# Four runs of phases for each field, and each field's picked rows added by TensorE

**Profile.** How to read it: one execution, slowest core, us unless ns; L and a number is a source line. 1 busy time by engine, 2 the same in 40 slices (tenths; PEclk the granted TensorE clock), 3 DMA queues, 4 the chain that set the end, 5 groups by cost and what they waited for, 6 DMA issues and landing times.

```text
span 359.9 us, 5317 instructions
## 1 busy us (share of the span) xinstructions
PE 345.7 (96%) x1865; PEld 233.8 (65%) x1865; DVE 249.2 (69%) x494; ACT 264.8 (74%) x216; POOL 255.6 (71%) x270
## 2 busy tenths in 40 slices
PE   7759998999999999999999999999999999999996
PEld 3427755776677677756766776676677677757762
DVE  8866648546975796496769757846975796487623
ACT  3647956897789488859866884997798588859812
POOL 7777777777777777777777777777777777777200
PEclk9878998999999999999999999999999999999998
DMA  8897889659637933983496389449636943323100
GB/s 211 154 328 214 146 151 309 201 80 330 169 26 157 336 85 27 283 272 26 101 344 138 25 193 317 75 69 299 210 25 128 352 101 55 26 26 27 14 0 1
DMA packets 67255, 54.26 MB, mean 151 GB/s; under 512 B 19994, under 2 KB 63130, under 8 KB 67230
## 3 DMA queue, kind: packets, MB, share of 16 engines
q1 hardware_dynamic: 54860, 44.81, 39.3%
q0 software_dynamic: 8192, 8.40, 21.8%
q10 hardware_dynamic: 4178, 0.72, 1.1%
HBM read 53.74 MB, written 0.17 MB: 150 GB/s over the span
## 4 chain that ended last, share of the span: by engine, by line
PE 90%; SPq 4%; DMA 2%; ACT 1%; issue 1%; DVE 1%; ACTq 0%
PE looked_ps L876 64%; PE projected_ps L857 16%; PE hidden_ps L909 4%; DMA table_end<-in_L_rec_tables 2%; SPq L318 2%; PE looked_ps L888 2%; PE projected_ps L851 2%; PE hidden_ps L947 1%; SPq L365 1%; PE projected_ps L898 1%; ACT onehot L450 1%; PE hidden_ps L940 0%; DVE tableT L668 0%; SPq L331 0%; PE hidden_ps L930 0%
## 5 line engine op out<-in xcount | busy, mean ns | idle before, releaser
L422 POOL DMA_INDIRECT emb<-in_L_rec_tables,row_index x256 | 252.3, 986 | 78.9 <-issue 77.1
L450 ACT ACTIVATE onehot<-key,bias 128x2048 fp32r<-128x2048 int16 (+1 forms) x123 | 235.7, 1955 | 28.0 <-PE looked_ps L876 23.5
L876 PE MATMUL looked_ps<-onehot,parts 128*128 128x512 f32 x960 | 244.4, 406 | 2.6 <-DVE parts L695 2.3
L876 PEld LDWEIGHTS looked_ps<-onehot,parts 128*128 128x128 f32 x960 | 176.7, 191 | 63.9 <-issue 18.3
L668 DVE STREAM_TRANSPOSE tableT<-table 128x1024 f32<-128x1024 f32 x60 | 74.2, 1237 | 3.6 <-DMA table_end<-in_L_rec_tables 3.4
L857 PE MATMUL projected_ps<-tableT,w_bd 128*64 128x256 f32 x480 | 66.8, 400 | 5.2 <-DVE tableT L668 5.2
L674 DVE STREAM_TRANSPOSE own<-projected_ps 128x256 f32<-128x256 f32 x60 | 25.9, 432 | 57.0 <-PE projected_ps L857 56.5
L471 ACT ACTIVATE parts<-diff 128x256 fp32r<-128x256 f32 x60 | 24.6, 410 | 46.7 <-DVE diff L682 46.6
L857 PEld LDWEIGHTS projected_ps<-tableT,w_bd 128*64 128x64 f32 x480 | 29.7, 138 | 36.9 <-issue 23.0
L695 DVE TENSOR_TENSOR parts<-diff,parts 128x256 fp32r<-128x256 f32 x60 | 24.7, 412 | 9.8 <-ACT parts L471 9.7
L706 DVE SCALAR_TENSOR_TENSOR picked<-h_bc,part_f,looked_ps 128x512 f32<-128x512 f16 x36 | 24.5, 741 | 5.3 <-PE looked_ps L888 5.2
(11 more groups left out here) (106 smaller groups left out, 70.7 us busy)
## 6 DMA issues: line engine op xcount, KB each, us to landing
table<-in_L_rec_tables SPq DMA_DIRECT2D x9, 3072.0 KB
h_bc<-digits_dram SPq DMA_DIRECT2D x10, 512.0 KB, 4.6
emb<-in_L_rec_tables,row_index POOLq DMA_INDIRECT x256, 3.9
row_bc<-digits_dram SPq DMA_DIRECT2D x8, 512.0 KB
e_bc<-digits_dram SPq DMA_DIRECT2D x20, 128.0 KB, 5.4
table<-in_L_rec_tables SPq DMA_DIRECT2D x1, 1536.0 KB
table<-in_L_rec_tables SPq DMA_DIRECT2D x1, 1024.0 KB, 8.1
table<-in_L_rec_tables SPq DMA_DIRECT2D x1, 512.0 KB
```

Source lines behind the costliest of these rows:

```text
L422: pool.indirect_dma_start(out=emb[:, tg % BUFFERS, f, t4 * D:(t4 + 1) * D], out_offset=None, in_=rows_v, in_offset=bass.IndirectOffsetOnAx ...
L450: act.activation(onehot[:, (s * WHOLE + g) % SLOTS, cols], key[:, s % 2, cols], ACT.Sigmoid, bias=bias[:, g:g + 1], scale=-STEEP).then_inc ...
L876: last = pe.matmul(looked_ps[q][:, :], parts[:, m % PART_SLOTS, part, k * P:(k + 1) * P], onehot[:, (s * WHOLE + g) % SLOTS, q * BANK:(q + ...
```

**Timings so far.**

| | before |
|---|---|
| median of the runs | 360.32 us (360.12 to 363.11) |
| profiled execution: its own time, its span | 361.83 us, 359.9 us |
| granted TensorE clock, mean | 0.978 |
| busy, of the whole span: TensorE, VectorE, ScalarE, GpSimd | 345.7, 249.2, 264.8, 255.6 us |
| busy between 207 and 240 us (33 us): the same four | 33.00, 23.91, 26.24, 25.08 us |
| granted clock from 8 to 42, 42 to 75, 75 to 340 us | 0.85, 0.95, 1.00 |
| VectorE's sums of picked rows | 32, 20.6 us |
| TensorE's 960 look-up matmuls, 480 records of projections | 244.4, 66.8 us |

**Reference program.**

```python
# B, F, D, DENSE, CARD = 2048, 26, 64, 13, 12500; H_BOT, H_TOP = 8, 16; all float32
def reference(dense_x, sparse_x, tables, w1, b1, w2, b2, tw1, tb1, tw2, tb2):
    dense_out = relu(dense_x @ w1 + b1) @ w2 + b2                        # [B, 64]
    emb = vmap(lambda t, idx: t[idx], in_axes=(0, 1), out_axes=1)(tables, sparse_x)   # [B, 26, 64]
    interaction = concatenate([emb.reshape(B, 26 * 64), dense_out], axis=1)
    logits = relu(interaction @ tw1 + tb1) @ tw2 + tb2                   # [B, 1]
    return sigmoid(logits)
```

**Patch.** The seven phases of a field are put into four runs, of 1, 2, 2 and 2 phases. TensorE projects all phases of the next run ahead of a run's look-ups; VectorE turns the tables two runs ahead (three buffers in place of two), and there are four slots of parts in place of three. Each of fields 0 to 8 is now added to `hidden_ps` by TensorE with four matmuls, on the two sides in turn, in the second run of the field after it (in the fourth of the last field); VectorE's sums are gone, and its picks come at the start of the next field's first run. The chunks are dealt out by run: 24 of the 32 in the loop (before: 28) and eight held (before: four). At the start the digits of fields 1 to 9 are made inside the first run, no longer ahead of it, and some of them share the memory of `first_picked`. At the end the two sides are summed before the last three held chunks, and the output is made in parts of three quarters and one quarter in place of two halves.

```diff
@@ -47,6 +48,7 @@
     UNITS = QS * H_TOP
     LAST_TG = TGS - 1
     SIDES = 2
+    ENDING = 3
 
     LOOKED_UP = 10
     GATHERED = F - LOOKED_UP
@@ -73,10 +75,9 @@
     HALF = P // HALVES
     BANKS_HALF = BANKS // HALVES
     ORDER = [half * BANKS_HALF + k for k in range(BANKS_HALF) for half in range(HALVES)]
-    LEAD = 2
-    PART_SLOTS = LEAD + 1
+    PART_SLOTS = 4
     SLOTS = 3
-    TURNED_TABLES = 2
+    TURNED_TABLES = 3
     STEEP = 1024.0
     SPACE = 16
     KEY, NONE, HH, E1, DIGITS = 0, 1, 2, 3, 4
@@ -85,24 +86,32 @@
 
 
 
-    DENSE_PHASE = 3
-    SIDE_CLOSED = PHASES - 2
-    FIRST_PHASE, PHASE, LAST_PHASE, ADD, ISSUED, GATHER, LANDS = 13.0, 4.95, 1.8, 0.43, 5.0, 1.276, 4.5
-    chunks_of_phase, taken, time = [], 0, FIRST_PHASE
-    for m in range(PHASES):
-        s, i = divmod(m, FIELD_PHASES)
+    FIELD_RUNS = [[0], [1, 2], [3, 4], [5, 6]]
+    RUNS = [[s * FIELD_PHASES + i for i in run] for s in range(LOOKED_UP) for run in FIELD_RUNS]
+    BEGIN, MIDDLE, KEYS, END = range(len(FIELD_RUNS))
+    assert PAIRED == 6 and max(len(run) for run in RUNS) <= TURNED_TABLES
+
+
+
+    DENSE_RUN = 2
+    SIDE_CLOSED = len(RUNS) - 1
+    FIRST_RUN, RUN_TIMES, ADD, ISSUED, GATHER, LANDS = 16.0, (5.5, 9.15, 8.9, 5.2), 0.43, 5.2, 1.285, 4.5
+    FEW, MANY = (0, 1, 2, 1), (1, 3, 3, 0)
+    chunks_of_run, taken, time = [], 0, FIRST_RUN
+    for r in range(len(RUNS)):
+        s, i = divmod(r, len(FIELD_RUNS))
         here = []
-        while taken < len(CHUNKS) and DENSE_PHASE + 3 < m < SIDE_CLOSED and 0 < i < PAIRED and                 len(here) < (2 if s == LOOKED_UP - 1 else 1):
+        while taken < len(CHUNKS) and DENSE_RUN + 2 < r < SIDE_CLOSED and \
+                len(here) < (MANY if s == LOOKED_UP - 1 else FEW)[i]:
             tg, pair = CHUNKS[taken]
             last_gather = (tg * T4 + T4 - 1) * GATHERED + PAIRS[pair][-1] + 1
             if time < ISSUED + GATHER * last_gather + LANDS:
                 break
             here.append(taken)
             taken += 1
-        chunks_of_phase.append(here)
-        time += (PHASE if i < PAIRED else LAST_PHASE) + ADD * len(here)
+        chunks_of_run.append(here)
+        time += RUN_TIMES[i] + ADD * len(here)
     HELD = range(taken, len(CHUNKS))
-    HELD_TURNED = [HELD[0:2], HELD[2:TURNED]]
 
 
     def step_of(whole):
...
@@ -185,11 +193,8 @@
 
         local_wrap, local_wrapped = (of_digits(n).rearrange("p s t -> p t s") for n in range(2))
         h_whole, h_apart, h_moved = (of_digits(n) for n in range(2, 5))
-        blk_q1, run_h, q0_h, above, groups_above = (of_digits(n).bitcast(i32) for n in range(5, 10))
-        local = sb("local", [P, LOOKED_UP, TILES], i32)
-        key_digit = sb("key_digit", [P, LOOKED_UP, TILES], i32)
-        beyond = sb("beyond", [P, LOOKED_UP, TILES])
-        digit_i = sb("digit_i", [P, DIGITS, LOOKED_UP, TILES], i32)
+        beyond = of_digits(10)
+        blk_q1, run_h, q0_h, above, groups_above, key_digit = (of_digits(n).bitcast(i32) for n in (5, 6, 7, 8, 9, 11))
         digits = sb("digits", [P, LOOKED_UP, DIGITS, TILES], f16)
         digitsT = sb("digitsT", [P, 2, LOOKED_UP * SUB], f16)
         e_bc = sb("e_bc", [P, BANKS_HALF * BANK], f16)
@@ -211,15 +216,19 @@
         diff = sb("diff", [P, 2, PAIR * P])
         parts = sb("parts", [P, PART_SLOTS, 2, PAIR * P], f32r)
         onehot = sb("onehot", [P, SLOTS, B], f32r)
-        picked_sum = sb("picked_sum", [P, B])
-
-        dense_sb = picked_sum[:, 0:TILES * SUB].rearrange("p (t k) -> p t k", k=SUB)
-
-
-
-        second_side, both_sides, active = (picked_sum[0:UNITS, n * BANK:(n + 1) * BANK] for n in range(3))
-        result = picked_sum[0:QS, 3 * BANK:4 * BANK]
-        held_second = both_sides[:, LAST_TG * P:BANK]
+        first_picked = sb("first_picked", [P, B])
+
+        dense_sb = first_picked[:, 0:TILES * SUB].rearrange("p (t k) -> p t k", k=SUB)
+        sparse_sb = first_picked[:, TILES * SUB:TILES * (SUB + F)].bitcast(i32)
+        made_of_digits = first_picked[:, TILES * (SUB + F):TILES * (SUB + F + (1 + DIGITS) * LOOKED_UP)].bitcast(i32)
+        local = made_of_digits[:, 0:LOOKED_UP * TILES].rearrange("p (s t) -> p s t", t=TILES)
+        digit_i = made_of_digits[:, LOOKED_UP * TILES:].rearrange("p (k s t) -> p k s t", k=DIGITS, t=TILES)
+
+
+
+        second_side, both_sides, active = (first_picked[0:UNITS, n * BANK:(n + 1) * BANK] for n in range(3))
+        result = first_picked[0:QS, 3 * BANK:4 * BANK]
+        held_second = second_side[:, LAST_TG * P:BANK]
 
         hidden_ps = pb("hidden_ps")
         dense_ps = pb("dense_ps")
@@ -227,7 +236,7 @@
         projected_ps = [pb(f"projected_ps{k}") for k in range(2)]
         held_ps = projected_ps[(PHASES - 2) % 2]
         logits_ps = [dense_ps, looked_ps[0]]
-        END_COLS = [slice(0, BANK // 2), slice(BANK // 2, BANK)]
+        END_COLS = [slice(0, LAST_TG * P), slice(LAST_TG * P, BANK)]
 
         sparse_loaded = sem("sparse_loaded")
         first_loaded = sem("first_loaded")
...
@@ -300,12 +309,8 @@
         EARLY = (2, 6)
         TABLE_LOADS = 3
         RUN_UP = 15
-        STORE_PHASES = (0, 2)
-        ROWS_PHASE = 1
-        SUM_PHASES = (0, 1)
-        LAST_COLUMNS_PHASE = 2
-        KEY_PHASES = (3, 4)
-        FIRST_KEY_PHASES = (4, 5)
+        STORE_RUNS = (0, 1)
+        ROWS_RUN = 1
         DENSE_WEIGHTS = 4 + 4 + 4
         HEAD_WEIGHTS = QS + 1
 
@@ -479,37 +484,39 @@
                 columns_of(0, slice(q * BANK, (q + 1) * BANK), first_columns if n < BANKS - 1 else onehot_ready)
                 if n == 1:
                     high(0)
-            make_onehot(1)
-            high(1)
-            for m in range(PHASES):
-
-                s, i = divmod(m, FIELD_PHASES)
-                first = s * WHOLE + PAIR * (i + 1)
-                made = [first + k for k in range(PAIR)] if i < PAIRED and first < LOOKED_UP * WHOLE else []
-                if made:
-                    make_onehot(made[0])
-                if m + LEAD < PHASES:
-                    high(m + LEAD)
-                for w in made[1:]:
-                    make_onehot(w)
-                if m in STORE_PHASES:
-                    k = STORE_PHASES.index(m)
+            for w in range(1, SLOTS):
+                make_onehot(w)
+            for r, run in enumerate(RUNS):
+
+                made = [w + SLOTS for m in run if m % FIELD_PHASES < PAIRED for w in range(pairs(m) * PAIR - PAIR, pairs(m) * PAIR)
+                        if w + SLOTS < LOOKED_UP * WHOLE]
+                nexts = RUNS[r + 1] if r + 1 < len(RUNS) else []
+                for k in range(max(len(made), len(nexts))):
+                    if k < len(made):
+                        make_onehot(made[k])
+                    if k < len(nexts):
+                        high(nexts[k])
+                    if r == ROWS_RUN and k == 1:
+                        act.wait_ge(digits_stored[0], DMA)
+                        load_digits(act, 1, 0, row_bc[:, :, :].bitcast(f16), rows_loaded)
+                if r in STORE_RUNS:
+                    k = STORE_RUNS.index(r)
                     act.wait_ge(digits_turned, k + 1)
                     act.dma_start(digits_dram.rearrange("s k (p j) -> p s k j", p=P)[:, :, k, :],
                                   digitsT[:, k, :].rearrange("p (s j) -> p s j", j=SUB)).then_inc(digits_stored[k], DMA)
-                if m == ROWS_PHASE:
-                    act.wait_ge(digits_stored[0], DMA)
-                    load_digits(act, 1, 0, row_bc[:, :, :].bitcast(f16), rows_loaded)
-                if m == DENSE_PHASE + 2:
+                if r == DENSE_RUN + 1:
                     act.wait_ge(bottom_in_psum, 1)
                     act.activation(bottomT[:, :], dense_ps[0:QS * H_BOT, :], ACT.Relu, bias=b1_sb[:, 0:1])\
                        .then_inc(bottom_ready, 1)
-                if m == SIDE_CLOSED + 1:
+                if r == SIDE_CLOSED:
                     act.wait_ge(second_closed, 1)
                     act.activation(second_side[:, :], hidden_ps[UNITS:SIDES * UNITS, :], ACT.Copy).then_inc(second_taken, 1)
 
             def active_units(n):
-                act.wait_ge(sides_summed, n + 1)
+                if n == 0:
+                    act.wait_ge(sides_summed, 1)
+                else:
+                    act.wait_ge(held_summed, 2)
                 act.activation(active[:, END_COLS[n]], both_sides[:, END_COLS[n]], ACT.Relu).then_inc(active_ready, 1)
 
             def results(n):
@@ -519,12 +526,13 @@
                                logits_ps[n][0:QS, :].rearrange("p (g t j) -> p g t j", t=T4, g=TGS)[:, tgs, :, :],
                                ACT.Sigmoid, bias=tb2_sb[:, 0:1]).then_inc(result_ready, 1)
 
-            act.wait_ge(chunk_added, len(CHUNKS))
-            act.activation(held_second[:, :], held_ps[UNITS:SIDES * UNITS, 0:P], ACT.Copy).then_inc(held_taken, 1)
             act.wait_ge(head_weights, fill(HEAD_WEIGHTS))
             active_units(0)
+            results(0)
```

(167 more changed lines are left out.)

**After the run.** The kernel now needs 0.81% more time.

The changed kernel takes 364.74 us (median of 11 runs, 362.42 to 366.44), the kernel before, in runs beside it, 361.78 us (also eleven, 360.12 to 363.53; the 360.32 of the table above is the median of three). The ratio is 1.0081 with an interval of 1.0051 to 1.0111: slower by 0.8%.

A forecast was written before the change was run, and what follows sets the result against it. From the third field on TensorE was taken to bound the kernel. 360.3 + 14.5 (additions) - 10 (joinings) - 3 (waits for picks) + 1.5 (start) + 0.6 (end) = 363.9; stated as 363.5 us, range 354 to 370.

The forecast's parts named there:

- An addition: Picked rows go through TensorE for nine fields: eight more additions of four banks, 1.8 us each, cost 14.5 us.
- Joinings: Fewer changes between look-ups and projections: three joinings in each of ten fields, 0.25 to 0.5 us each, save 10 us likeliest.
- The strongest way to the other side: Each joining saves 0.7 us, so 21 us in place of 10, about 353 us; faster by over 1% had 0.25.
- Waits for the picks: A field's first look-ups wait for VectorE's picks; two projections ahead hide that, 0.3 us for each field, 3 us saved.
- The sums are free: VectorE's 32 sums, 20.6 us, are not on the path, so their removal pays nothing by itself.
- The start: At the start phase 1's low parts stand behind another turn and whole runs wait for VectorE: 1.5 us lost.
- The end: Four more held chunks leave the loop, 2.1 us less; more turns and additions behind the last pick, 2.7 more: 0.6 us.

The follow-up runs named there:

- the additions alone: Kernel before with its seven phases, VectorE's sums gone, each field's picked rows added by TensorE in the next field's third phase: 375.03 us, ratio 1.0375.
- the kernel with four held chunks: Changed kernel with four chunks held to the end in place of eight, the new order of the end kept: 367.76 us, ratio 1.0164.

**Why the prediction was right, and where a step missed.**

The forecast was 363.5 us with a range of 354 to 370, 0.9% more than before; measured were 364.74 us, a ratio of 1.0081. The largest single chance, 0.48, had been given to slower by over 1%, where the time did not fall; it fell within 1%, which had 0.27.

**Main cause.** TensorE is the bound and its list is serial, so eight more additions of a field's picked rows cost their full length, about 1.8 us each, 14 in all. Joining seven phases into four runs gives back about 13: 9 in changes between look-ups and projections, nearly 4 in waits for the picks; the end costs 1.3 more than four chunks fewer in the loop save. On the chip the additions alone take 13.5 us more than the kernel before (375.03 us, ratio 1.0375); the four runs alone, with the sums left on VectorE, are faster (353.93 us, 0.9774); the whole change with eight of its nine additions left out takes 350.07 us (0.9697) and with them 364.74. VectorE's 20.6 us of sums, which the change removes, lay off the path before: their absence gave nothing back beyond about 1 us.

**An addition, forecast at 1.8 us each, 14.5 in all: right.** With the additions left out, a field is shorter by 1.75 to 1.78 us in seven fields, which makes 14.1 for eight. That an addition is paid in full was to be expected from two facts of the profile before: TensorE was busy for 33.00 of 33 us in the middle of the kernel, VectorE for 23.91. The Trainium skill says, in "TensorEngine Tiling (Array Packing)", Key Properties, that different tiles can execute LdWeights and Matmul in parallel. By that rule, the trace agrees: four matmuls of picked rows that take the two halves in turn last 1.89 us in the changed kernel, four on one half 3.65 in the kernel with four held chunks.

**Joinings (phases put side by side, so that TensorE changes less often between projections and look-ups), forecast at 10 us: right, with about 9 measured.** Before, a block of 16 look-up matmuls and the way to the next projection took 3.90 us; 32 in one go take 7.52 and not 7.80. A projection ahead of look-ups took 1.01 us; two take 1.87. A whole field without a chunk took 30.95 us before; with the runs but no addition it takes 30.11 with a chunk. A chunk costs 0.43, as four more of them made the loop 1.73 us longer. So the joinings and the picks save 1.27 us. Of these 1.27 us 0.36 is the wait for the picks, so that 0.91 is left for three joinings, 0.30 for each and 9.1 for thirty. The same page of the Trainium skill says, under Key Properties, that "Changing tiling mode (not just tile) drains the TensorE". The trace agrees that a change costs: look-ups here use 128 columns of weights and projections 64, and joining two blocks of look-ups gives 0.28 us. The strongest way to the other side had each joining at 0.7 us, which would have made the kernel faster; the runs show less than half of that.

**Waits for the picks, forecast at 3 us: right, a little too small.** A field's first look-ups took 4.22 to 4.41 us from their start to the next start in eight fields; behind two projections they take 3.85 to 3.89. That is 0.43 for each field on average, 3.9 for nine.

**The sums are free, so that their removal pays nothing: right for seven phases, not quite for four runs.** With seven phases it was so. With four runs and the sums on VectorE, chunks come to TensorE late: its loads of the chunks' weights wait 4.6 us in all for the turns, against 0.5 in the changed kernel, a projection is followed by its chunks after 1.20 us in place of 0.92, and the kernel is about 3 us slower than without sums or additions. The forecast had no such term. It would have changed nothing in its sum, which is that of a kernel without the sums, but it changes what their removal is worth: 3 us, for 14 on TensorE.

**The start, forecast at 1.5 us lost: too large, as far as is known.** Up to the first field's last small look-ups the profile after is 0.8 us shorter, but that holds three joinings, 0.9 us; without them the start is 0.1 longer. The step took the low parts behind one more turn to be a loss. TensorE has to wait for the landing of the table either way (idle for 3.83 us before and 4.82 after, until a table is turned). A wait that the forecast did not name is there too: 2.17 us for the last columns, just ahead of the first field's last small look-ups, where the kernel before has none; 1.58 us of idle time behind them (for the dense layer's activation) is gone in exchange. How the rest divides among the moved steps is open. The clock has a part: TensorE was granted 0.85 of full speed between 25 and 42 us before and 0.90 after. The first field's last small look-ups start between 50.6 and 54.1 us in five profiles of kernels with four runs, and at 53.0 and 52.9 in two with seven phases; so the size of this term is below what single profiles tell.

**The end, forecast at 0.6 us (2.1 less for four chunks in the loop, 2.7 more behind): too small.** The end became 3.0 us longer, and the four chunks that left the loop made it 1.7 us shorter, as holding only four again showed. That leaves 1.3. The reason given was more turns and additions behind the last picks. Their number was the smaller part of it: with four held chunks instead of eight and the new order, the end took 13.3 us in place of 13.7. With four held chunks and the end of the kernel before, it took 10.6. The cost is the new order, as a whole: turning the last three chunks behind the sum of the sides puts three turns, two more sums, an activation and a small product behind the last picked row.

That the forecast difference (363.5 against 360.3, 3.2 us) came so near the measured one (3.0) is in part luck. The joinings gave 0.9 us less than forecast and the end cost 0.7 more; the waits for the picks gave 0.9 more and the start cost about 1.4 less; and these misses nearly cancel.

**What to carry to other kernels.**

Where one engine's list has no gaps, price every line by the distance from its start to the next start, and move work onto that engine only if it is shorter there than the wait it ends: here 1.8 us on TensorE replaced 2.6 us on VectorE which had cost nothing, or about 0.4 in four runs. Test the parts of a change apart: the runs alone were worth 2.3%, and the part that came with them took it all back. At the end of a kernel ask what stands behind the last result that arrives; a chunk that has landed long ago should be turned before it, not after.

**What the runs showed of the hardware.**

Some of GpSimd's gathers are slower beside VectorE's sums. The timeline of the kernel before:

```profile
228.07 0.94 POOL L422 DMA_INDIRECT emb<-in_L_rec_tables,row_index  x1 [0.30 <-issue]
228.50 1.29 DVE L712 TENSOR_TENSOR picked_sum<-picked_sum,picked 128x512 f32<-128x512 f32 x2
229.32 1.29 POOL L422 DMA_INDIRECT emb<-in_L_rec_tables,row_index  x1 [0.31 <-issue]
```

Both gathers run beside the sums; the first keeps 0.94 us, and the one that starts while a sum is under way takes 1.29. Of the 26 gathers of this profile that overlap a sum 13 take 1.26 to 1.47 us and 13 take 0.94 to 0.99. Over the kernel the mean is 986 ns before and 958 after, and the last gather starts at 327.25 us in place of 334.24. The Trainium skill says in "SBUF — State Buffer", Who interferes with whom, that a VectorE instruction with two SBUF inputs contends with a GpSimd instruction that reads SBUF; the trace agrees for one half of these gathers and not for the other. Gathers of up to 1.39 us stand also where VectorE works without sums, at the last columns and a chunk's turn, so the sums are not the only cause. It cost nothing: VectorE never sat idle for gathered rows ahead of a chunk's turn.

The start varies from run to run, and the clock with it. TensorE's wait for the fourth table turn, which waits for a table to land, is 4.82 us in the profile after and 6.93 in that of a kernel with the same start and another end. Between 52 and 56 us the granted clock was 0.57 in the profile after (half speed for most of it), behind 2.17 us in which TensorE sat idle; in the kernel without additions it was 1.00 behind an idle time of 2.20 us, and the stretch over the next field was 1.5 us shorter than the missing addition explains. Of the eleven runs of the changed kernel, the three with a mean granted clock of 0.991 took 362.42 to 363.76 us, and the six with 0.980 or 0.981 took 364.74 to 366.44.
